# First tile of a cross network: five groups as whole products, and two DMA queues for its start

## What was changed

The first tile's layer 0 has three groups, and its layer 1 two, of a new kind "d": DVE multiplies them from `xk_ps` into SBUF buffers of their own (three, in tile 1's half of `x0_pairs`), and PE multiplies them in f32 by the staged weights `w_sb`; no rounding by ACT, no remainder, two f32 instructions of PE a chunk. The order of the groups of tile 0 in these layers is new. Tile 0's layer 0 goes into `acc[1]`. SP loads tile 1's chunks only after PE has used the five groups. The loads of tile 0's `x0_other` are issued by ACT, no longer by SP ahead of the chunks. POOL gathers one row group fewer before tile 0's layer 1 and spreads the others anew; `SECOND_IDLE` is 10, not 17. The other tiles are as before. The diff, cut to its core:

```diff
@@ -67,6 +67,12 @@
 WIDE = 2
+FIRST_GROUPS = [[("d", 0, 2), ("d", 2, 2), ("d", 4, 2), ("p", 6, 1)],
+                [("d", 0, 2), ("d", 4, 2), ("p", 2, 2), ("s", 8, 2), ("p", 6, 2), ("s", 10, 2),
+                 ("p", 12, 2), ("s", 14, 2), ("p", 18, 2), ("s", 16, 2)]]
+WHOLE = [[(c, k) for what, c, k in groups if what == "d"] for groups in FIRST_GROUPS]
 def of_kind(kind, layer):
     return [(c, k) for what, c, k in GROUPS[layer] if what == kind]
@@ -74,6 +80,12 @@
 S = [len(of_kind("s", layer)) for layer in range(3)]
 PL = [len(of_kind("p", layer)) for layer in range(3)]
 S_TILE, P_TILE = sum(S), sum(PL)
+W = [len(groups) for groups in WHOLE]
+assert W[0] == S[0] and WHOLE[0] == of_kind("s", 0) and WHOLE[1] == of_kind("s", 1)[:W[1]]
+assert all([(c, k) for what, c, k in FIRST_GROUPS[layer] if what == kind] == of_kind(kind, layer)[skipped:]
+           for layer in range(2) for kind, skipped in (("s", W[layer]), ("p", 0)))
+S_START = -W[1]
 SPLIT_RING = 4
 PSUM_RING = 2
 PLAIN_RING = 5
@@ -91,12 +103,12 @@
 GATHERS_AFTER = [(1, 2), (2, 3), (3, 4), (4, 5), (5, GJ)] + [(GJ, GJ)] * (P_TILE - 5)
 CARRY = 1
-FIRST_GATHERS = 5
-FIRST_GATHERS_AFTER = [(5, 6), (6, 7), (7, 8), (8, 9), (9, GJ)] + [(GJ, GJ)] * (P_TILE - 5)
+FIRST_GATHERS = 4
+FIRST_GATHERS_AFTER = [(4, 5), (5, 6), (6, 6), (6, 6), (6, GJ)] + [(GJ, GJ)] * (P_TILE - 5)
 assert len(GATHERS_AFTER) == len(FIRST_GATHERS_AFTER) == P_TILE
-FIRST_IDLE, SECOND_IDLE = (20, 14), 17
+FIRST_IDLE, SECOND_IDLE = (20, 14), 10
 assert WIDE * WIDE * LAYER == N and S[0] >= WIDE
 H1, H2 = 512, 256
 EARLY = 2
@@ -148,6 +160,8 @@
         dense_h1 = sb("dense_h1", [P, H1 // P, BATCH])
         assert 2 * (CHUNKS0 + CHUNKS) * LAYER <= 14 * N
         dense_sb, wt1d_sb = x0_pairs[0:DIM, 1, 14, :], x0_pairs[0:DIM, 1, 15, :]
+        whole = [x0_pairs[:, 1, c:c + WIDE, :] for c in (16, 18, 14)]
         wt3_sb = sb("wt3_sb", [P, H2 // P])
         bt1_sb = sb("bt1_sb", [P, H1 // P])
         bt2_sb = sb("bt2_sb", [P, H2 // P])
@@ -187,6 +201,7 @@
             sem("split_ready"), sem("hi_ready"), sem("lo_ready"), sem("split_used"))
         plain_ready, plain_used = sem("plain_ready"), sem("plain_used")
+        whole_ready, whole_used = sem("whole_ready"), sem("whole_used")
         acc_read = [sem(f"acc{i}_read") for i in range(3)]
         xk_in_psum = [sem(f"xk{i}_in_psum") for i in range(3)]
@@ -221,10 +236,10 @@
         def split_buffer(g, parity):
-            return (S[0] + g + parity * S_TILE) % SPLIT_RING
+            return (S_START + g + parity * S_TILE) % SPLIT_RING
         def psum_buffer(g):
-            return (S[0] + g) % PSUM_RING
+            return (S_START + g) % PSUM_RING
         def plain_buffer(g):
@@ -233,6 +248,15 @@
         OTHER_INC = 16 * (len(SECTIONS) - 1)
         QUAD_INC = 16
         STORED_INC = 32
+        def load_other(eng, t, parity):
+            a = x0_dram[t, 0]
+            for i, (first, end) in enumerate(zip(SECTIONS, SECTIONS[1:])):
+                eng.dma_start(x0_other[first:end, parity, :],
+                              bass.AP(tensor=a.tensor, offset=a.offset + (first + i) * N,
+                                      ap=[[N, end - first], [1, N]])
+                              ).then_inc(other_in[parity], 16)
         block = ctx.enter_context(nc.Block())
@@ -241,15 +265,6 @@
             by_partition = ids.rearrange("t (p j) -> p t j", j=GJ)
             sp.dma_start(ids_sb[:, 0:2, :], by_partition[:, 0:2, :]).then_inc(first_ids_loaded, 16)
             sp.dma_start(ids_sb[:, 2:, :], by_partition[:, 2:, :]).then_inc(ids_loaded, 16)
-            def load_other(t, parity):
-                a = x0_dram[t, 0]
-                for i, (first, end) in enumerate(zip(SECTIONS, SECTIONS[1:])):
-                    sp.dma_start(x0_other[first:end, parity, :],
-                                 bass.AP(tensor=a.tensor, offset=a.offset + (first + i) * N,
-                                         ap=[[N, end - first], [1, N]])
-                                 ).then_inc(other_in[parity], 16)
             def store(t, odd, half):
@@ -282,8 +297,8 @@
                 load_chunks(t, parity, QUAD * q, QUAD, quad_in[parity][q])
             store(0, 0, 0)
             sp.wait_ge(x0_stored[0], STORED_INC)
-            load_other(0, 0)
             for q in range(EARLY_QUADS):
                 load_chunks(0, 0, QUAD * q, WIDE, pair_in[q])
@@ -294,17 +309,18 @@
             sp.wait_ge(w_split, 3)
             sp.wait_ge(dense_ready, H1 // P)
             sp.wait_ge(x0_stored[1], STORED_INC)
-            load_other(1, 1)
+            load_other(sp, 1, 1)
+            sp.wait_ge(whole_used, sum(W))
             for q in range(QUADS):
                 load_quad(1, 1, q)
             def refill(t, parity, half):
                 after_next = t + 2 if isinstance(t, int) else sp.snap(t + 2)
-                s = at(sp, t, S_TILE, S[0])
+                s = at(sp, t, S_TILE, S_START)
                 sp.wait_ge(x0_stored[parity], at(sp, half, STORED_INC, 2 * STORED_INC))
                 sp.wait_ge(split_used, s + (S[1] + S[0] + EARLY_USED))
-                load_other(after_next, parity)
+                load_other(sp, after_next, parity)
                 for q in range(EARLY_QUADS):
                     load_quad(after_next, parity, q)
                 sp.wait_ge(split_used, s + S_TILE)
@@ -481,23 +497,24 @@
                 nc.scalar.copy(rows_now[:, odd, :], row_table[:, t, :] if isinstance(t, int) else
                                row_table[:, bass.ds(t, 1), :].rearrange("p o j -> p (o j)")).then_inc(rows_numbered, 1)
+            act.wait_ge(x0_stored[0], STORED_INC)
+            load_other(act, 0, 0)
             x0_to_psum(0, OTHER_INC)
             act.wait_ge(rows_added, 2)
             number_rows(2, 0, STORED_INC)
-            for i in range(S[0]):
-                round_group(0, i, S[0], i - S[0], 0)
-            act.wait_ge(split_used, S[0])
+            act.wait_ge(plain_used, PL[0])
             act.wait_ge(direct01_free, 1)
-            relu(direct01[lower, :], acc[0][lower, :], 0, lower)
+            relu(direct01[lower, :], acc[1][lower, :], 0, lower)
             act.wait_ge(xk_in_psum[1], 1)
-            relu(xk_sb[lower, 0, :], acc[0][upper, :], 0, upper)
-            relu(xk_sb[upper, 0, :], acc[0][upper, :], 0, upper).then_inc(xk_in_sbuf[1], 1)
+            relu(xk_sb[lower, 0, :], acc[1][upper, :], 0, upper)
+            relu(xk_sb[upper, 0, :], acc[1][upper, :], 0, upper).then_inc(xk_in_sbuf[1], 1)
             act.wait_ge(xk_in_sbuf[1], 1)
             act.sem_inc(acc_read[0], 1)
             def tile(t, parity, half):
-                s = at(act, t, S_TILE, S[0])
+                s = at(act, t, S_TILE, S_START)
                 next_other = at(act, half, OTHER_INC, OTHER_INC * (1 + parity))
                 before = (t - 1) if isinstance(t, int) else act.snap(t - 1)
                 if is_last(t):
@@ -506,7 +523,7 @@
                                         (wt2_sb, wt2.rearrange("(c p) n -> p c n", p=P)),
                                         (wt3_sb[:, :], wt3), (bt2_sb[:, :], bt2)):
                         load(out, source, mlp_loaded)
-                for i in range(S[1]):
+                for i in range(W[1] if isinstance(t, int) and t == 0 else 0, S[1]):
                     round_group(1, i, s, i, parity)
                     if i == 1 and not (isinstance(t, int) and t == 0):
                         evacuate2(before, 1 - parity, s)
@@ -539,7 +556,7 @@
                                  s + (S[1] + S[0]))
             all_tiles(act, tile)
-            evacuate2(TILES - 1, (TILES - 1) % 2, S_TILE * TILES)
+            evacuate2(TILES - 1, (TILES - 1) % 2, S_START + S[1] + S[2] + S_TILE * (TILES - 1))
             act.wait_ge(mlp_loaded, 16 * 4)
@@ -614,34 +631,46 @@
                 split_weights(layer)
             dve.wait_ge(bias_loaded, 16)
             dve.wait_ge(xk_in_psum[0], 1)
-            for i in range(S[0]):
-                c, k = of_kind("s", 0)[i]
+            def multiply_whole(layer, i):
+                c, k = WHOLE[layer][i]
+                g = W[0] * layer + i
+                if g >= len(whole):
+                    dve.wait_ge(whole_used, g + 1 - len(whole))
+                nc.vector.tensor_tensor(whole[g % len(whole)], x0_pairs[:, 0, c:c + k, :],
+                                        over_chunks(xk_ps[0][:, :], k), ALU.mult).then_inc(whole_ready, 1)
+            dve.wait_ge(dense_ready, H1 // P)
+            for i in range(W[0]):
+                c, k = WHOLE[0][i]
                 dve.wait_ge(quad_in[0][c // QUAD] if c % QUAD else pair_in[c // QUAD], QUAD_INC)
-                multiply(0, i, S[0], i - S[0], 0)
-                if i:
-                    rest(0, i - 1, S[0], i - 1 - S[0], 0)
-            rest(0, S[0] - 1, S[0], -1, 0)
-            def feed(layer, parity, feeding, used):
-                dve.wait_ge(split_used, used)
+                multiply_whole(0, i)
```

(57 more changed lines are left out.)

## The computation

```python
e = jnp.stack([tbl_0[ids[:, 0]], ...
               tbl_38[ids[:, 38]]], axis=1)          # (512, 39, 16)
x0 = xk = e
for idx, (W, b) in enumerate([(w0, b0), (w1, b1), (w2, b2)]):   # 128 maps each
    z = jax.nn.relu(jnp.einsum('bhd,bkd,hks->bsd', x0, xk, W) + b[None, :, None])
    if idx != 2:
        xk = z[:, :64, :]
        direct.append(z[:, 64:, :])
    else:
        direct.append(z)
logit = jnp.sum(jnp.concatenate(direct, axis=1), axis=-1)
h = jnp.concatenate([logit, dense_ctx], axis=1)
h = relu(h @ W_top1 + b_top1); h = relu(h @ W_top2 + b_top2); y = h @ W_top3
```

## Baseline

| what | value |
|---|---|
| time, median of 3 runs | 634.63 us (634.32 to 634.86) |
| profiled execution, its span | 634.04 us, 631.9 us |
| PE busy | 611.8 us (97%) |
| DVE busy | 558.9 us (88%) |
| POOL busy | 515.8 us (82%) |
| ACT busy | 349.7 us (55%) |
| DVE split L593, 128x1024, x224 | 273.3 us, mean 1227 ns |
| DVE prod_lo L602, 128x1024, x224 | 272.3 us, mean 1219 ns |
| PE acc L699 (f32, two instructions a chunk) x608 | 284.3 us |
| PE granted clock | 9 (90% or more of full speed) in all 40 slices |

### Its profile

One profiled execution on the slowest core, in us unless ns is written; L12 is line 12 of the kernel. 1 busy time (PEld: TensorE's weight loads), 2 busy tenths in 40 slices (PEclk: granted clock), 3 DMA queues, 4 the chain that ended last, 5 costly groups with the idle time before them and its releaser, 6 DMA issues.

```text
span 631.9 us, 7453 instructions
## 1 busy us (share of the span) xinstructions
PE 611.8 (97%) x2059; PEld 386.2 (61%) x2059; DVE 558.9 (88%) x510; ACT 349.7 (55%) x450; POOL 515.8 (82%) x324
## 2 busy tenths in 40 slices
PE   4699999999999999999999999999999999999998
PEld 1556566666666666666666666666666666666553
DVE  1489999999999999999999999999999999999662
ACT  3545647464565647465655647465655647465323
POOL 6676998989898998989898998989898998739060
PEclk9999999999999999999999999999999999999999
DMA  9688371917345371916445281826445281812000
GB/s 226 212 267 314 108 252 41 337 30 263 116 161 193 108 269 34 336 36 247 132 151 202 84 293 27 322 57 224 153 152 203 71 306 28 310 39 68 0 0 1
DMA packets 75245, 100.65 MB, mean 159 GB/s; under 512 B 15809, under 2 KB 30657, under 8 KB 75234
## 3 DMA queue, kind: packets, MB, share of 16 engines
q1 hardware_dynamic: 65536, 94.57, 43.3%
q10 hardware_dynamic: 4578, 4.66, 2.6%
q0 software_dynamic: 5120, 1.29, 1.8%
HBM read 94.10 MB, written 6.39 MB: 159 GB/s over the span
## 4 chain that ended last, share of the span: by engine, by line
PE 89%; DVE 4%; DMA 2%; ACT 2%; POOL 1%; issue 1%; SPq 0%; DVEq 0%; ACTq 0%
PE acc L699 40%; PE acc L708 31%; PE acc L713 16%; DVE split L593 2%; DVE prod_lo L602 2%; POOL gathered L330 1%; PE split L779 1%; DMA x_pairs<-x_scratch 1%; ACT xk_sb L448 1%; DMA gathered<-tables,rows_now 1%; PE split L720 1%; ACT prod_hi L443 0%; DMA x_scratch<-gathered 0%; DMA ids_sb<-ids 0%; PE xk_ps L784 0%
## 5 line engine op out<-in xcount | busy, mean ns | idle before, releaser
L339 POOL TENSOR_TENSOR plain<-x_pairs,xk_sb 128x1024 f32<-128x1024 f32 x144 | 341.3, 2391 | 51.0 <-ACT xk_sb L448 50.0
L443 ACT CAST prod_hi<-split 128x1024 fp32r<-128x1024 f32 x224 | 224.9, 1013 | 198.0 <-DVE split L593 197.4
L593 DVE TENSOR_TENSOR split<-x_pairs,xk_ps 128x1024 f32<-128x1024 f32 x224 | 273.3, 1227 | 19.9 <-DMA x_pairs<-x_scratch 4.9
L699 PE MATMUL acc<-plain,w_plain 128*128 128x512 f32 x608 | 284.3, 592 | 0.0
L602 DVE TENSOR_TENSOR prod_lo<-split,prod_hi 128x1024 fp32r<-128x1024 f32 x224 | 272.3, 1219 | 10.3 <-ACT prod_hi L443 10.3
L708 PE MATMUL acc<-prod_hi,w_lo 128*128 128x512 f32 x448 | 234.5, 523 | 5.2 <-ACT prod_hi L443 5.2
L330 POOL DMA_INDIRECT gathered<-tables,rows_now x160 | 153.8, 961 | 39.0 <-issue 33.8
L708 PE MATMUL acc<-prod_hi,w_hi 128*128 128x512 f32 x448 | 176.0, 393 | 0.0
L699 PEld LDWEIGHTS acc<-plain,w_plain 128*128 128x128 f32 x608 | 114.7, 189 | 88.6 <-issue 76.3
L713 PE MATMUL acc<-prod_lo,w_hi 128*128 128x512 f32 x448 | 140.2, 394 | 1.4 <-DVE prod_lo L602 1.2
L708 PEld LDWEIGHTS acc<-prod_hi,w_lo 128*128 128x128 f32 x448 | 84.4, 188 | 54.2 <-issue 38.6
(11 more groups left out here) (38 smaller groups left out, 72.4 us busy)
## 6 DMA issues: line engine op xcount, KB each, us to landing
x_pairs<-x_scratch SPq DMA_DIRECT2D x78, 1024.0 KB, 7.0
x_scratch<-gathered SPq DMA_DIRECT2D x16, 360.0 KB, 2.7
gathered<-tables,rows_now POOLq DMA_INDIRECT x160, 6.0
x_other<-x_scratch SPq DMA_DIRECT2D x32, 80.0 KB
x_pairs<-x_scratch SPq DMA_DIRECT2D x4, 512.0 KB, 6.2
x_other<-x_scratch SPq DMA_DIRECT2D x16, 96.0 KB
wt_sb<-wt ACTq DMA_DIRECT2D x2, 512.0 KB, 4.1
x_scratch<-gathered SPq DMA_DIRECT2D x16, 30.0 KB, 2.5
```

The lines of the kernel that those rows point to most:

```text
L339: nc.gpsimd.tensor_tensor(plain[:, plain_buffer(g), 0:k, :], x0_pairs[:, parity, c:c + k, :], over_chunks(xk[:, parity, :], k), ALU.mult). ...
L443: nc.scalar.copy(prod_hi[:, buf, 0:k, :], split[:, psum_buffer(g), 0:k, :]).then_inc(hi_ready, 1)
L593: nc.vector.tensor_tensor(split[:, psum_buffer(g), 0:k, :], x0_pairs[:, parity, c:c + k, :], over_chunks(xk_ps[parity][:, :], k), ALU.mult ...
L699: last = nc.tensor.matmul(out, w_plain[layer][:, g, j, :], plain[:, slot, j, :], start=start, stop=False)
```

## Measured

The kernel needs nearly the same time, 0.24% more.

The changed kernel takes 634.66 us (median of 20 runs, 633.29 to 636.07), the kernel before 633.09 us in the 20 runs beside them (631.79 to 634.86). The ratio is 1.0024, 95% interval 1.0015 to 1.0033: slower by about a quarter of a per cent. The profiled execution takes 635.77 us, its span is 632.7 us.

What follows compares the result with a forecast made beforehand. PE is full from 64.40 us, so only an earlier layer 2 of tile 0 pays: 3.1 us from layer 0 and 2.4 from layer 1, together 5.5 to 5.9, less about 0.9, gain 5.2: 629.4 us, between 628.3 and 631.2.

Steps and rivals of the forecast that it cites:

- the sum: Start of layer 2 of tile 0: savings in layers 0 and 1, less tile 1's chunk wait, give 5.2 us gained.
- the overlap of the two queues: Layer 0 of tile 0: chunks issued 1.2 us sooner, counted as 1.0 us with the other factor sharing the DMA engines.
- The way to the other side: Tile 0's layer 0: other factor lands near 31 us, layer 0 passes 40 us, about 636 us; slower had chance 0.02.
- the named way: The same late landing near 31 us, idle products pushing layer 0 past 40 us; slower had chance 0.02.
- The two remainders less in layer 1: Layer 1 of tile 0: two remainders leave DVE, which saves 2.4 us more.
- The wait for the whole buffers before tile 1's chunks: Before tile 1's chunk loads: the added wait, over at about 40.5 us, should cost nothing.
- the 0.9 us that had been counted: Tile 1's chunks: they land near 47.5 us, DVE wants them near 46.4 us; about 0.9 us taken back.
- the sum's own terms: Layer 0 of tile 0: from about 28.5 us, three 1.72 us groups and one 0.9 us chunk end near 34.4 us.
- the 5.2 us: Layer 2 of tile 0: starts near 59.2 us, 5.2 us gained, and nothing later gives it back.

## Review

### Why the prediction was wrong

The prediction was 629.4 us, between 628.3 and 631.2 us, with 0.93 for faster; measured were 634.66 us against 633.09 us before, a ratio of 1.0024 (1.0015 to 1.0033).

**The cause.** The main cause is a late transfer. The three loads of tile 0's other factor (`x0_other`, 256 KB), issued by ACT beside the chunks and no longer by SP ahead of them, landed at 29.0 us instead of 24.8 us. PE, whose 14 idle products wait for them, stood idle for 6.5 us, its granted clock fell to half (0.50 in 30 to 32 us), and the idle products then took 5.86 us instead of 3.42 us before any real work. Layer 0 ended at 41.05 us instead of 37.47 us. Putting SP's order back, with the whole groups kept, gave 630.07 us against 632.80 us; the ACT queue alone, in the kernel before, gave 635.71 us. So the change is one part that gains about 2.7 us and one that loses more.

The two parts do not add up. Alone they are worth 2.7 us less and 2.9 us more, which makes 0.2 us more; together they took 1.6 us more. Beside the whole groups ACT's queue cost some 4.4 us (ratios 1.0024 and 0.9955). The traces show how: in the kernel before the late landing moved the end of layer 0 by 1.7 us (37.47 to 39.17 us), with the whole groups by 6.9 us (34.18 to 41.05 us). Before, PE was busy for 3.38 of the 6 us from 29 to 35 us and could catch up; with the whole groups the 5.15 us of their products stand on PE's path in full. That this is the whole difference was not tried. And of the 1.6 us only some 0.8 us lie inside the span (the profiled spans are 631.9 and 632.7 us); the rest is a longer time outside it in 11 of the 20 runs, whose cause stays open.

**Where the sum failed.** The step that failed is the overlap of the two queues. The sum said that the chunks, issued 1.2 us sooner, come 1.0 us sooner, as the other factor shares the DMA engines with them; a later landing of the other factor itself was put at nothing, without a row to say so. The sharing was charged to the chunks, but the delay fell on the other factor: 8 us from issue to landing instead of 3. With the chunks held back it was again 3.0 us, from the same queue. Every product of layer 0 needs the other factor, only the first needs the first chunk; so the small transfer was the urgent one, and SP's order had given it the engines to itself. The Trainium skill, "DMA: Bandwidth & Descriptors", section "Issuing engines are not separate DMA queues", says that DMAs from several issuing engines run on the same 16 DMA engines and interleave, so that spreading them saves only the time of issuing. The runs agree: in 24 to 29 us of the changed kernel SP's queue had 90.7% of the 16 engines and ACT's 12.7%. They add the price: 1.1 us of issuing saved on SP (three issues), 5 us more until the landing.

**The way to the other side was named and given too small a chance.** The prediction told it: the other factor lands behind the chunks, near 31 us, the idle products that wait for it push layer 0 past 40 us, and the kernel takes about 636 us. Measured were 29.0 us, 41.05 us and 634.66 us. All ways to a slower kernel had a chance of 0.02 together, and no row had been read against this one: the trace of before shows 394 GB/s at a full DMA share in 27 to 29 us, that is, chunks queued deep on the engines which the small loads would have to share.

**What the named way left out.** It named the idle products behind the wait, but no fall of PE's clock. By rows: DVE's first product was ready at about 30.9 us, and PE took it at 34.84 us. Of these 3.9 us, 2.4 us are the clock (5.86 less 3.42 us for the same 14 products), and the remaining 1.5 us are idle products that stand behind the wait. With 28 idle products ahead of the wait and none behind it, the clock stayed at 1.00, layer 0 ended at 36.34 us although the other factor landed at 28.00 us, and the kernel took 630.57 us (632.80 us for the kernel before, beside it).

**What was right.** The end is set by when layer 2 of tile 0 starts, since PE is full from then on: it started 0.8 us later and the profiled span grew by 0.8 us. The two remainders less in layer 1 were counted at 2.4 us, and layer 1 took 2.8 us less (18.06 against 20.83 us). The whole groups cost 1.72 us each on PE. The wait for the whole buffers before tile 1's chunks cost nothing that the chain shows, even in the changed kernel, where it held SP's issue of them back until 47.65 us.

With SP's order back, layer 0 ended at 34.18 us, where the sum had 34.4 us, DVE waited 0.91 us for tile 1's chunks, the 0.9 us that had been counted, and layer 2 started at 59.10 us, where 59.2 us had been predicted. (From "about 28.5 us" the sum's own terms, three times 1.72 us and 0.9 us, give 34.6 us and not 34.4.)

**What was luck.** That agreement flatters the sum: the kernel's median fell by 2.7 us, not 5.2 us. The profiled run of before, from which all terms were read, was a late one, with a span of 631.9 us where the median of 15 runs was 630.6 us; its first chunk took 5.3 us to land (22.89 to 28.23 us), and 4.2 us in the kernel with SP's order (22.31 to 26.47 us). The sum took that one landing for the rule. The profiled run with SP's order was 0.6 us shorter than the median of its five, and 0.7 us of the gain in span was lost again outside the span. The 634.63 us from which the 5.2 us were taken off was the median of three runs; 20 runs gave 633.09 us.

### What to carry to other kernels

Before moving a small, urgent load to a second queue, look at what the DMA engines will be busy with at that moment: if large transfers start at the same time, the second queue takes away the priority that issue order gave. Work that keeps PE busy belongs ahead of the wait that it bridges, not behind it, and there must be enough of it for a late landing; here both were changed at once, and which of them counted more was not tried. And a change made of two parts is read part by part, and then together: one of these gains 2.7 us alone, the other costs 2.9 us alone, but 4.4 us beside the first.

### What the runs showed of the hardware

- A second DMA queue beside a full one got a small share: 127 packets against 730 in 24 to 29 us of the changed kernel, although its transfer was not through until 29.0 us. 256 KB took 8.0, 6.8 and 6.5 us from issue to landing in the three kernels that had it beside the chunks (issued at 21.02, 21.31 and 21.55 us, landed at 29.04, 28.06 and 28.00 us), and 3.0 us without them. The first and the third of these differ by 1.5 us although their loads are the same. How the engines choose between the queues was not tried.
- PE's clock fell to 0.50 after a time without work (5.7 us with ACT's queue in the kernel before, 6.5 us in the changed kernel), and was still there for the products that followed, 14 of which took 5.99 and 5.86 us instead of 3.42 us; with products all the way from 23.3 to 29 us it stayed at 1.00.
- The device time exceeds the span by 2.1 to 2.5 us in some runs and by 2.9 to 3.6 us in others: of 20 runs of the changed kernel 11 were of the second kind, of 5 with SP's order put back 3, and the one with the chunks held back, while 15 runs of the kernel before, the 9 with ACT's queue alone and the 6 with the idle products moved all had 2.1 or 2.2 us. This extra 1 us or so lies outside what the trace covers, and its cause stays open; it is a part of why the medians of the times moved otherwise than those of the spans.
